# Reordering the softmax normalisation in attention and loading the feed-forward residual tiles into four buffers

## The edit

In attention, both reciprocal closures become due at the first key step of the next group (before: first and second), and the tail at the fourth (before: third).

In the feed-forward, the residual loads of a block get four buffers in place of two (the two new ones in a part of `RQ` that is unused in this stage) and a semaphore each, and all four loads are issued ahead of the block's layer norm. Before, each stood in the loop, behind the store of the tile before it in SyncE's program order, and waited for the addition two tiles earlier. Now each waits for the addition that last read its buffer, one block earlier.

```diff
                         queue.append((kstep[0] + 1, mk_rfn(0, pvm0)))
-                        queue.append((kstep[0] + 3, mk_rfn(1, pvm1)))
-                        queue.append((kstep[0] + 5, norm_tail))
+                        queue.append((kstep[0] + 2, mk_rfn(1, pvm1)))
+                        queue.append((kstep[0] + 7, norm_tail))
...
+        xr4 = (xr2_b[0], xr2_b[1],
+               RQ[:, 36864:38912].bitcast(F32), RQ[:, 38912:40960].bitcast(F32))
+        XRSEM = ("tb", "rb", "k6", "k7")
...
+            for j in range(NSUPT):
+                gt = g0 + j
+                ww = [pf.get(("residrd", u - 1, j))]
+                if u == 0 and j < 2:
+                    ww += [pv.get(("bz2tr", W2T - 1)), t_tiny] + bw2_wtoks[-2:]
+                if u == 0 and j >= 2:
+                    ww += [x2_all, t_ones if j == 2 else t_maskt]
+                t_xr = kb.dma(Sy, XRSEM[j], xr4[j],
+                              x2s[gt * 128:(gt + 1) * 128, :], waits=ww)
+                pf[("xrt", j)] = t_xr
             for j in range(NSUPT):
                 gt = g0 + j
                 sq_i, tt = divmod(gt, NT)
-                xr = xr2_b[j % 2]
+                xr = xr4[j]
                 yb = ybb[j]
                 t_y = pf[("tev", u, j)]
-                ww = [pf.get(("residrd", u, j - 2)),
-                      pf.get(("residrd", u - 1, NSUPT - 2 + (j % 2)))]
-                if u == 0 and j < 2:
-                    ww += [pv.get(("bz2tr", W2T - 1)), t_tiny] + bw2_wtoks[-2:]
-                t_xr = kb.dma(Sy, ("tb", "rb")[j % 2], xr,
-                              x2s[gt * 128:(gt + 1) * 128, :], waits=ww)
                 t_y2 = kb.op(V, lambda e, yb=yb, xr=xr: e.tensor_add(yb, yb, xr),
-                             waits=[t_y, t_xr])
+                             waits=[t_y, pf[("xrt", j)]])
```

## The computation

```python
x: (16, 2048, 1024) f32; 16 heads of 64; hidden size 4096
Q = rope(x @ Wq.T); K = rope(x @ Wk.T); V = x @ Wv.T
logits = Q @ K.T / sqrt(64)          # causal: future keys at -inf
attn = (softmax(logits) @ V) @ Wo.T
x = layernorm(x + attn)
bw = lambda w: mean(abs(w), axis=1, keepdims=True) * sign(w)   # binarised weights
h = gelu(x @ bw(w1).T + b1)
out = h @ bw(w2).T + b2
x = layernorm(x + out)
```

## Baseline

| | before |
|---|---|
| median of 2 runs | 3879.94 us (3815.85 to 3944.03) |
| profiled execution, its own time | 3821.12 us |
| span of its slowest core (of 3800.5 to 3819.4) | 3819.4 us |
| PE busy | 2510.6 us (66%) |
| ACT busy | 1512.5 us (40%) |
| DVE busy | 1009.8 us (26%) |
| mean granted TensorE clock of that core | 0.776 |

### Profiler output for the unedited kernel

How to read it: one execution, slowest core, us unless ns; L and a number is a source line. 1 busy time by engine, 2 the same in 40 slices (tenths; PEclk the granted TensorE clock), 3 DMA queues, 4 the chain that set the end, 5 groups by cost and what they waited for, 6 DMA issues and landing times.

```text
span 3819.4 us, 33625 instructions; the slowest of 8 cores (3800.5 to 3819.4 us)
## 1 busy us (share of the span) xinstructions
PE 2510.6 (66%) x11026; PEld 1021.0 (27%) x11026; DVE 1009.8 (26%) x1392; ACT 1512.5 (40%) x2338; POOL 233.0 (6%) x375
## 2 busy tenths in 40 slices
PE   2995565767848965657767641167759586595865
PEld 0442121212213421112212221133324233242432
DVE  0663323222124643222221262201020201202012
ACT  0555263746824543546747563231211212122120
POOL 0000000000000000000000011111011010110101
PEclk9995676777879975667777755578879798797987
DMA  6100101000011100000010053323232231322313
GB/s 125 39 23 4 46 5 46 4 30 18 3 40 61 34 35 32 20 30 19 4 45 3 19 182 121 105 99 111 75 124 75 80 100 67 111 93 94 88 50 99
DMA packets 68824, 225.34 MB, mean 59 GB/s; under 512 B 12210, under 2 KB 16306, under 8 KB 67634
## 3 DMA queue, kind: packets, MB, share of 16 engines
q0 software_dynamic: 32960, 117.46, 10.9%
q1 hardware_dynamic: 35698, 105.74, 8.2%
HBM read 185.42 MB, written 41.94 MB: 60 GB/s over the span
## 4 chain that ended last, share of the span: by engine, by line
PE 47%; DVE 19%; ACT 13%; DMA 10%; issue 9%; SPq 1%; another core or an unknown queue 1%; DVEq 1%; POOL 0%; ACTq 0%; POOLq 0%
PE psA L593 6%; PE psB L893 6%; PE psA L925 6%; PE psE L893 5%; ACT RB L616 4%; PE psB L563 4%; DMA RS<-xs 3%; PE psE L563 3%; PE psA L482 3%; PE psE L925 3%; PE psB L925 3%; DMA RB<-x2s 3%; ACT RS L636 2%; DVE RS L661 2%; DMA RW<-w 2%
## 5 line engine op out<-in xcount | busy, mean ns | idle before, releaser
L616 ACT ACTIVATE RB<-psA,kn 128x512 bf16<-128x512 f32 (+3 forms) x1280 | 714.8, 627 | 358.0 <-PE psA L593 242.7
L593 PE MATMUL psA<-RQ 64*128 64x512 bf16 (+3 forms) x1280 | 370.8, 424 | 134.1 <-ACT RB L616 123.5
L893 PE MATMUL psB<-RW,RQ 128*128 128x512 bf16 x1024 | 265.9, 407 | 231.0 <-ACT RW L900 220.1
L482 PE MATMUL psA<-RW,RB 128*128 128x512 bf16 x512 | 187.7, 533 | 230.0 <-DVE RS L494 190.9
L925 PE MATMUL psA<-RW 128*128 128x512 bf16 x1024 | 262.8, 379 | 7.4 <-ACT RW L900 7.4
L944 DVE TENSOR_TENSOR RS<-psA,b2s 128x1024 f32<-128x1024 f32 x16 | 18.8, 1220 | 917.8 <-PE psE L925 917.8
L269 PE MATMUL psA<-RW,RB 128*128 128x512 bf16 x1024 | 229.6, 383 | 41.8 <-DMA RW<-woT 28.5
L658 DVE CAST RS<-RS 1x1024 bf16<-1x1024 f32 x64 | 43.6, 681 | 775.2 <-ACT RS L642 775.2
L893 PE MATMUL psE<-RW,RQ 128*128 128x512 bf16 x1024 | 248.2, 386 | 0.0
L563 PE MATMUL psB<-RB,RQ 128*65 128x512 bf16 (+3 forms) x640 | 230.4, 436 | 10.0 <-ACT RB L616 8.4
L563 PE MATMUL psE<-RB,RQ 128*65 128x512 bf16 (+3 forms) x640 | 229.7, 435 | 9.5 <-ACT RB L616 7.8
(11 more groups left out here) (142 smaller groups left out, 2828.3 us busy)
## 6 DMA issues: line engine op xcount, KB each, us to landing
RW<-bw2s POOLq DMA_DIRECT2D x256, 256.0 KB, 2.9
RS<-xs SPq DMA_DIRECT2D x64, 512.0 KB, 3.7
x2s<-RS SPq DMA_DIRECT2D x32, 512.0 KB, 2.9
RW<-w POOLq DMA_DIRECT2D x32, 512.0 KB, 4.9
RW<-w POOLq DMA_DIRECT2D x8, 2048.0 KB, 10.0
RB<-x2s SPq DMA_DIRECT2D x32, 512.0 KB, 4.8
RS<-x2s SPq DMA_DIRECT2D x16, 512.0 KB, 5.1
bw2s<-RB POOLq DMA_DIRECT2D x32, 256.0 KB, 3.6
```

Of the source, the lines that this page charges most:

```text
L482: bank=bank: e.matmul(bank, attn_sup[:, hp * 512 + j * 128: hp * 512 + (j + 1) * 128], wo_b[:, hp * 1024 + piece * 512: hp * 1024 + (piece ...
L593: coff=coff, qw=qw: e.matmul(psA[:, sl * 512 + coff:sl * 512 + qw], k_fm[e64:e64 + 64, hp * S + k * 128:hp * S + (k + 1) * 128], q_fm[e64: ...
L616: k=k, hh=hh, qw=qw: e.activation(pt_sb2[k % 2][:, eh * 512 + coff: eh * 512 + qw], psA[:, sl * 512 + coff:sl * 512 + qw], AF.Exp, bias=mb ...
L893: e.matmul(ps[:, q0:q1], bw1T[:, dc * FF + fc * 128: dc * FF + (fc + 1) * 128], x2_fm[:, dc * SUP + q0:dc * SUP + q1], start=(dc == 0), st ...
```

## Expected

It took the feed-forward's serial layer-norm chain and attention's group-start chain through ScalarE and VectorE as bounds: 3821 - 123 - 64 = 3634 us. It predicted 3635 us, 8 times in 10 between 3560 and 3715.

## On the chip

New time over old: 0.9514, so faster.

| | before | after |
|---|---|---|
| median | 3864.56 us (10 runs) | 3630.25 us (12 runs) |
| ratio after/before | | 0.9514, 95% interval 0.9502 to 0.9527 |
| profiled execution | 3821.12 us | 3630.7 us |
| span of its slowest core | 3819.4 us | 3629.2 us |
| mean granted TensorE clock of that core | 0.776 | 0.781 |

The change makes the kernel 4.9% faster.

A forecast was written before the change was run, and what follows sets the result against it.

The forecast's parts named there:

- The feed-forward term, -123 us: Feed-forward layer norm: four buffers let residual loads run during the second matmul, removing all 123.4 us of VectorE's 24 waits.
- The claim that nothing takes their place: Feed-forward: no new wait seen replacing the residual-load waits; additions, statistics and stores stay, so all 123 us counts.
- The attention term, -64 us: Attention group starts: later tail fills TensorE's broadcast wait; 1 us net gain for each of 64 groups.
- The named mechanism: Attention group start: TensorE stands at the broadcast until VectorE's split (L661) ends, 2.2 us after the second reciprocal.
- the two amounts behind the 1 us: Attention, per group: 2.2 us of broadcast waiting, against 1.3 us delay of the first exponentials, some of which comes back.
- The step that failed in it: Attention: a tail one step later fills the wait with a 1.53 us key step; the earlier second reciprocal costs 1.3 us.
- The feared way to the other side: Attention: longer idle at group starts lowers the clock to 0.62, adding about 176 us, ending at 3874 us; little weight.

## Afterwards

### Why the prediction was right

The main cause of the measured gain lies in the feed-forward: each residual load stood behind a store in SyncE's program order, and that store waited for the end of the tile before, so three loads of four lay open in a serial chain. Taking them out of it gave 123.4 of the 190.2 us between the two profiled spans. Attention gave 62.3 us, where TensorE no longer waits for the split of the reciprocals.

- **The feed-forward term, -123 us, was right.** It took all the time that VectorE waited for residual loads before, 123.4 us in 24 waits. The feed-forward became 123.4 us shorter, from 1293.5 to 1170.1 us, and the waits went to none. The claim that nothing takes their place held: a block's stores now follow each other 5.8 us apart, where it was 11.5 to 12.7 us, and TensorE's wait for the next block's GELUs fell from 220.1 to 108.6 us.
- **It is the place in the order, not the number of buffers.** The prediction named both: that SyncE can issue the load only after the store, and four buffers. With four buffers but each load behind the store again, the feed-forward took 1291.6 us and the addition waited 118.2 us, 24 times. With two buffers and each load ahead of the store, it took 1170.4 us and waited for no load. The Trainium skill's page "DMA: Bandwidth & Descriptors", in its section "Anatomy of one DMA — SWDGE (gpsimd) path", says that any semaphore wait happens on the issuing sequencer before dispatch. It says so of GpSimd's path; the trace fits it for SyncE, where a waiting store held up the load issued next: with four buffers and the old order the load was issued at 2748.91 us, right behind the store of 2748.52, though its buffer had been free since the block before.
- **The attention term, -64 us, had the right size, in part by luck.** Attention became 62.3 us shorter, close to the forecast 1 us for each of its 64 groups. The named mechanism, TensorE standing at the broadcast until VectorE has split the reciprocals, was the right one: that wait fell from 181.5 us in 64 groups to 9.8 us in 2. But the two amounts behind the 1 us were both too small: the prediction set 2.2 us of waiting, read from one group, against 1.3 us of delay of which some comes back; per group the wait fell by 2.7 us and 1.7 us were lost again.
- **The step that failed in it is which half brings the gain.** The prediction gave it to the later tail and booked the earlier second reciprocal as a cost of 1.3 us. With the reciprocal early and the tail in its old place the wait was 10.8 us and attention took 1770.3 us, 78.7 us less than before. With the tail late and the reciprocal in its old place the wait was 13.4 us and attention took 1786.0 us, 63.0 us less. Either half has the data ready in time. The cost that the prediction named is there: with the reciprocal alone TensorE's waits of score matmuls for exponentials rose from 123.5 to 205.0 us, 1.3 us per group. What it missed is that the same move also ends the wait at the broadcast, and for more than it costs. On top of the early reciprocal the late tail, booked as the gain, is a cost: attention took 1763.4 to 1770.5 us over the eight cores with the reciprocal alone and 1778.4 to 1786.7 us with the full change, some 16 us more. That rests on one trace with the reciprocal alone; the ratios to before, 0.9483 (0.9453 to 0.9513) and 0.9514 (0.9502 to 0.9527), point the same way, but their intervals still touch.
- **Why 172 us less waiting gave 62.** The rest came back on the same engine. TensorE's waits of score matmuls for exponentials rose from 123.5 to 195.7 us, and in attention it was busy 22.6 us longer with the same matmuls, at a mean granted clock of 0.70 instead of 0.71. In the full change the first exponentials of a group stand behind both reciprocals, which is the delay that the prediction named, but this is not all of it: with the late tail alone, where they do not, these waits rose too, to 164.9 us. The extra busy time came with the late tail: 45 us with it alone (1316.0 us over the whole of attention, where it was 1270.6 us before), and an estimated 3 to 11 us with the reciprocal alone (1273.8 us, with 30 of 4926 matmul records missing). Why the clock is lower with the tail late was not isolated.
- **The feared way to the other side did not come.** It had the clock in attention fall from 0.73-0.74 to 0.62. Over full attention stretches it went from 0.71 to 0.70.
- **The two terms add.** With attention put back and only the feed-forward changed the kernel ran at 0.9691 (0.9672 to 0.9711) of before, with a feed-forward of 1169.5 us and an attention of 1853.3 us, as each stage was by itself.

### What to carry to other kernels

When a load sits in a serial chain, look at what stands in front of it on the engine that issues it before adding buffers: a store that waits for the end of the work holds back every load behind it, and here the order alone was worth 123 us while two more buffers in the old order were worth nothing. A wait that ends on one late operand can be closed from either side, by making the operand earlier or by using it later; try each alone, since both together may buy less than the better one, as here. Removed waits are gain only as far as no other wait or work grows for it: it was 123 of 123 us where the loads simply moved ahead, and 62 of 172 us where TensorE's waits for exponentials rose by 72 us and its busy time by 23 us.

### What the runs showed of the hardware

The loads became slower and it cost nothing. The residual loads of 512 KB took a median of 4.8 us from issue to landing before, and the input tiles 5.1 and 6.2 us. The list of DMA issues after (tiles, queue, count, KB each, median us to landing) has, input tiles first,

```profile
RS<-x2s SPq DMA_DIRECT2D x16, 512.0 KB, 5.7
RW<-x2s SPq DMA_DIRECT2D x16, 512.0 KB, 7.1
RB<-x2s SPq DMA_DIRECT2D x16, 512.0 KB, 8.5
RQ<-x2s SPq DMA_DIRECT2D x16, 512.0 KB, 10.0
```

Eight loads issued one behind the other land later each, the last buffers' at twice the time of before; with some 100 us until the next layer norm, it waited for none of them.

In the groups read, TensorE's clock stays at its lower level well into a group. Three windows of after in one group, the gap at its start, the steps behind it and the later steps (stretch, length, busy us of PE, PEld, DVE, ACT and POOL, granted clock, share and GB/s of DMA):

```profile
1774.00:1777.70 3.70, 0.84 (x5) 0.22 (x4) 0.59 (x1) 3.25 (x6) 0.00 (x0) 0.84 0.00 0
1778.00:1786.50 8.50, 8.50 (x22) 1.94 (x22) 3.62 (x4) 5.23 (x10) 0.00 (x0) 0.50 0.00 0
1787.70:1794.40 6.70, 5.97 (x30) 2.41 (x29) 0.00 (x0) 5.91 (x13) 0.00 (x0) 1.00 0.01 2
```

Behind a gap in which it was busy 0.84 of 3.70 us, TensorE worked for 8.50 us without a pause at a granted clock of 0.50, its 1.2 GHz level, and only later at 1.00, 2.4 GHz. The Trainium skill's page "TensorE: Matmul & The Clock Gate", in its section "Part 1: The HAM clock gate", names an idle state at 1.2 GHz and a busy one at 2.4 GHz; the granted clocks of the two later windows are these two levels, though TensorE was busy for the whole of the one at the lower. In this group a key step (two score matmuls and two with V) takes 0.54 + 0.99 = 1.53 us at the lower level and 0.58 + 0.58 = 1.16 us at the higher one (1788.23 to 1789.38 us in the chain of waits). That the gap brings the low clock is argued from the order of these windows, and no run isolates it; if it does, the gap at the start of a group costs more than its own length. A stretch at 0.50 behind that gap was there before the change (1840.50 to 1845.10 us), and in the groups read it stays with the reciprocal early alone (1766.60 to 1774.20 us) and with the late tail alone (1781.30 to 1789.50 us).
